# Reordering TensorE's program within the selective-scan stage of a Mamba layer and a memory layer on one core

## The edit

`y_ps` instead of `o_ps` now holds the transposed B for `keep_column`. The fills of pairs 1 and 2 move to the end of the block before, each of the four add-ups stands alone among the fills (that of the last two pairs at the start of the next block), and the projection is issued in single steps. `turn_b` comes after the fill of pair 4 and waits for the gate instead of for the kept projection; the wait for the column moves into the following `turn`. ScalarE turns, keeps and seeds at pair 5 instead of pair 7, after the pair's decays instead of before them, and makes its diagonal tiles in another rhythm. VectorE gates the block before at pair 2 instead of pair 4.

```diff
--- before.py
+++ after.py
@@ -838,7 +838,7 @@
     PAST = [ALL - 4 - ALL, ALL - 1 - ALL, ALL - 2 - ALL] + [n - 3 for n in range(3, ALL - 1)] + [ALL - 3]
     NDIAG = 4 * NS
     AHEAD = 3
-    DIAGS = (1, 1, 1, 2, 2, 1, 1, 0)
+    DIAGS = (2, 1, 2, 1, 1, 0, 1, 1)
 
     with ExitStack() as ctx:
         w = Place(nc, ctx, "sc")
@@ -1067,7 +1067,7 @@
                     act.wait_ge(s_bt, g + 1)
                     if begun(g):
                         act.wait_ge(s_diag, NDIAG * g)
-                    nc.scalar.activation(b_col[:].rearrange("p k n -> p (k n)"), o_ps[:, 0:4 * NS], ACT.Copy).then_inc(s_col, 1)
+                    nc.scalar.activation(b_col[:].rearrange("p k n -> p (k n)"), y_ps[:, 0:4 * NS], ACT.Copy).then_inc(s_col, 1)
 
                 def make_diag(g, u, e):
                     n, k = divmod(e, 4)
@@ -1103,15 +1103,15 @@
                                 keep_state(g, i - 1, p + PAIRS - AHEAD)
                             elif past:
                                 keep_state(g - 1, KD - 1, p + PAIRS - AHEAD)
-                            if p == 3 and i == 0 and more:
-                                keep_column(g + 1)
-                            if p == 7:
+                            decays(g, i, p)
+                            if p == 5:
+                                if i == 0 and more:
+                                    keep_column(g + 1)
                                 if i + 1 < KD:
                                     keep_turned(g, i + 1)
                                 elif more:
                                     keep_turned(g + 1, 0)
                                 write_skip(g, i, i + 1 < KD or more)
-                            decays(g, i, p)
                             if p == 1 and i in (2, 4, 6) and past:
                                 keep_projection(act, g - 1, i // 2 - 1)
                             if p == 1 and i == 0 and len(past) > 1:
@@ -1129,12 +1129,14 @@
 
             @block.tensor
             def _(pe):
-                def turn(g, i):
+                def turn(g, i, column=1):
 
                     pe.wait_ge(s_duz[i % 4], 16 * (KD // 4 * g + i // 4 + 1))
                     before = KD * g + i - 1
                     if begun(before):
                         pe.wait_ge(s_yg, before)
+                    if i == 1:
+                        pe.wait_ge(s_col, column)
                     for k in range(4):
                         done = nc.tensor.matmul(y_ps[:, k * P:k * P + P], duz[:, i % 4, 0, k::4], keep.ident[:], is_transpose=True,
                                                 start=(k == 0), stop=(k == 3))
@@ -1142,12 +1144,12 @@
 
                 def turn_b(g):
                     pe.wait_ge(s_row, 16 * g + 16)
-                    before = KC * (g - 2)
+                    before = KD * (g - 1)
                     if begun(before):
-                        pe.wait_ge(s_o, before)
+                        pe.wait_ge(s_yg, before)
                     pe.sem_inc(s_free, 1)
                     for k in range(4):
-                        done = nc.tensor.transpose(o_ps[:, NS * k:NS * k + NS], b_row[:, k::4], keep.ident[0:NS, 0:NS])
+                        done = nc.tensor.transpose(y_ps[:, NS * k:NS * k + NS], b_row[:, k::4], keep.ident[0:NS, 0:NS])
                     done.then_inc(s_bt, 1)
 
                 def fill(g, u, i, p):
@@ -1186,39 +1188,43 @@
                         follows = i + 1 < KD or more
                         nxt = (g, u, i + 1) if i + 1 < KD else (g + 1, 1 - u, 0)
                         half = 4 * (i % 2)
-                        fill(g, u, i, 1)
-                        fill(g, u, i, 2)
+                        if i:
+                            add_up(g, i - 1, 3)
+                        elif past:
+                            add_up(g - 1, KD - 1, 3)
+                        fill(g, u, i, 3)
+                        fill(g, u, i, 4)
                         if i == 0 and more:
                             turn_b(g + 1)
-                            pe.wait_ge(s_col, g + 2)
                         if past:
-                            project(pe, g - 1, 1 - u, i // 2, half, half + 2)
-                        fill(g, u, i, 3)
-                        fill(g, u, i, 4)
-                        if i:
-                            add_up(g, i - 1, 2)
-                            add_up(g, i - 1, 3)
-                        elif past:
-                            add_up(g - 1, KD - 1, 2)
-                            add_up(g - 1, KD - 1, 3)
+                            project(pe, g - 1, 1 - u, i // 2, half, half + 1)
+                        if follows:
+                            turn(nxt[0], nxt[2], g + 2 if more else g + 1)
+                        if past:
+                            project(pe, g - 1, 1 - u, i // 2, half + 1, half + 2)
                         fill(g, u, i, 5)
+                        add_up(g, i, 0)
                         fill(g, u, i, 6)
-                        if follows:
-                            turn(nxt[0], nxt[2])
+                        add_up(g, i, 1)
+                        fill(g, u, i, 7)
                         if past:
-                            project(pe, g - 1, 1 - u, i // 2, half + 2, half + 4)
-                        fill(g, u, i, 7)
+                            project(pe, g - 1, 1 - u, i // 2, half + 2, half + 3)
                         if follows:
                             fill(*nxt, 0)
-                        add_up(g, i, 0)
-                        add_up(g, i, 1)
+                        if past:
+                            project(pe, g - 1, 1 - u, i // 2, half + 3, half + 4)
+                        if follows:
+                            fill(*nxt, 1)
+                        add_up(g, i, 2)
+                        if follows:
+                            fill(*nxt, 2)
 
                 turn_b(0)
                 pe.wait_ge(s_col, 1)
                 turn(0, 0)
-                fill(0, 0, 0, 0)
+                for p in range(3):
+                    fill(0, 0, 0, p)
                 chunks(pe, body)
-                add_up(NG - 1, KD - 1, 2)
                 add_up(NG - 1, KD - 1, 3)
 
             @block.vector
@@ -1251,9 +1257,9 @@
                     for i in range(KD):
                         for p in range(PAIRS):
                             recur(g, i, p, 0)
-                            if p == 4 and i:
+                            if p == 2 and i:
                                 gate(g, u, i - 1)
-                            elif p == 4 and past:
+                            elif p == 2 and past:
                                 gate(g - 1, 1 - u, KD - 1)
                             recur(g, i, p, 1)
                             if p == 3 and i in (3, 5, 7) and past:
```

## The program it belongs to

```python
def step(h, inp):
    u_t, d_t, b_t, c_t = inp
    dA = jnp.exp(d_t[..., None] * A)
    dBu = (d_t * u_t)[..., None] * b_t[:, None, :]
    h = dA * h + dBu
    y = jnp.einsum('bdn,bn->bd', h, c_t)
    return (h, y)
...
y = y + u * D_skip
y = y * silu(z)
out = y @ out_proj_w.T
...
x = x + layer0(group_norm(x))
x = x + layer1(group_norm(x))
```

## Baseline

| what | value |
|---|---|
| median of 3 runs | 4836.87 us (4832.58 to 4841.66) |
| time of the profiled execution | 4841.66 us |
| its span | 4839.9 us |
| granted TensorE clock, mean of the span | 0.981 |
| TensorE matmul busy | 4542.9 us (94%) |
| VectorE busy | 4098.0 us (85%) |
| ScalarE busy | 2966.9 us (61%) |
| GpSimd busy | 3363.5 us (69%) |
| VectorE scans, 2048 | 2424.4 us busy, mean 1273 ns |
| GpSimd multiplications by C, 1024 | 2388.8 us busy, mean 2376 ns |
| TensorE fills, 32768 instructions | 1045.1 us busy |
| TensorE add-ups, 4096 instructions | 938.2 us busy |

### Its profile

The page is one execution under the profiler, slowest core; times in us unless marked ns, Lnnn a source line. Parts: engine busy times, 40 slices in busy tenths (PEclk is TensorE's granted clock), DMA queues, the critical chain, the costliest instruction groups (busy, mean ns, idle before and its releaser), DMA issues. The chain is left out here.

```text
span 4839.9 us, 120025 instructions
## 1 busy us (share of the span) xinstructions
PE 4542.9 (94%) x47164; PEld 2988.6 (62%) x47164; DVE 4098.0 (85%) x4361; ACT 2966.9 (61%) x6018; POOL 3363.5 (69%) x1679
## 2 busy tenths in 40 slices
PE   6999899995899999999999999999998899999999
PEld 5666666663555555555555555555554688888787
DVE  7888888877999999999999999999997676776432
ACT  2666666665777767767777777677764454553211
POOL 0667677664999999999999999999997222222000
PEclk9999999997999999999999999999999999999999
DMA  4444443435233323332233323332332111111453
GB/s 169 142 151 170 162 146 133 153 125 176 67 98 98 98 84 94 98 98 89 89 99 103 103 81 100 96 98 82 98 100 80 48 70 79 79 78 79 194 205 139
DMA packets 195579, 538.39 MB, mean 111 GB/s; under 512 B 15904, under 2 KB 15920, under 8 KB 186016
## 3 DMA queue, kind: packets, MB, share of 16 engines
q1 hardware_dynamic: 190144, 482.41, 30.1%
q0 software_dynamic: 4960, 49.25, 2.6%
HBM read 329.22 MB, written 202.38 MB: 110 GB/s over the span
## 5 line engine op out<-in xcount | busy, mean ns | idle before, releaser
L1047 POOL TENSOR_TENSOR sc_hc<-sc_hc,sc_c_rep 128x1024 f32<-128x1024 f32 x1024 | 2388.8, 2376 | 147.9 <-ACT sc_state L1060 119.5
L1242 DVE TENSOR_TENSOR_SCAN sc_hc<-l_m,sc_state,sc_ring 128x512 f32<-128x512 f32 x2048 | 2424.4, 1273 | 33.3 <-PE sc_ring L1169 28.0
L1092 ACT ACTIVATE l_m<-l1s_v,l_neg_a 128x512 f32<-128x512 f32 x2048 | 1351.4, 707 | 7.8 <-DMA l1s_v<-spill 7.8
L1169 PEld LDWEIGHTS sc_ring<-sc_diag,l1s_iota 64*64 64x64 f32 x32768 | 899.5, 133 | 476.1 <-issue 474.5
L1169 PE MATMUL sc_ring<-sc_diag,l1s_iota 64*64 64x128 f32 x32768 | 1045.1, 274 | 59.9 <-DVE sc_hc L1242 44.5
L1179 PE MATMUL sc_y_ps<-sc_hc,sc_fold 128*64 128x512 f32 x4096 | 938.2, 600 | 0.0
L1060 ACT ACTIVATE sc_state<-sc_hc 128x2 f32<-128x2 f32 x1024 | 207.1, 202 | 632.1 <-DVE sc_hc L1242 631.5
L1179 PEld LDWEIGHTS sc_y_ps<-sc_hc,sc_fold 128*64 128x64 f32 x4096 | 272.2, 137 | 485.6 <-issue 467.1
L1502 POOL TENSOR_TENSOR l_count<-l_count,as_oh 128x1024 f32<-128x1024 f32 x64 | 182.4, 2851 | 506.9 <-DVE as_oh L1696 506.9
L923 PE MATMUL sc_o_ps<-l_et,l_sums 128*128 128x512 f32 x1024 | 499.4, 613 | 17.1 <-ACT l_count L913 11.9
L71 PE MATMUL fr_mm<-fr_xn_hi,l0f_w_in_hi 128*128 128x512 f32 x1024 | 435.9, 426 | 27.1 <-DVE fr_delta L708 11.8
(11 more groups left out here) (191 smaller groups left out, 6388.5 us busy)
## 6 DMA issues: line engine op xcount, KB each, us to landing
sc_duz<-spill SPq DMA_DIRECT2D x128, 768.0 KB, 6.0
l1s_v<-spill SPq DMA_DIRECT2D x256, 256.0 KB, 3.9
spill<-fr_z SPq DMA_DIRECT2D x64, 512.0 KB, 2.8
spill<-fr_u SPq DMA_DIRECT2D x32, 1024.0 KB, 9.9
spill<-fr_du SPq DMA_DIRECT2D x32, 1024.0 KB, 4.3
spill<-fr_delta SPq DMA_DIRECT2D x32, 1024.0 KB, 6.4
sc_c_rep<-bc SPq DMA_DIRECT2D x128, 256.0 KB, 4.2
soft<-l_et SPq DMA_DIRECT2D x16, 2048.0 KB, 6.2
```

The source lines that it names most:

```text
L1047: nc.gpsimd.tensor_tensor(hc[:, p], hc[:, p], c_rep[:, 2 * q:2 * q + 2, :], ALU.mult).then_inc(s_hp, 1)
L1092: nc.scalar.activation(da[:, p % 4, r, :], delta[:, i % 2, p % 2, :], ACT.Exp, scale=keep.neg_a[:, c:c + 1]).then_inc(s_da, 1)
L1169: done = nc.tensor.matmul(to[:, :, k::4], dut[rows, i % 2, k, HALF * h:HALF * h + HALF], diag[rows, u, 4 * q + c:4 * q + 4:2, k, :], start ...
L1242: nc.vector.tensor_tensor_scan(hc[:, p, r, :], da[:, p % 4, r, :], ring[:, SLOT[at], r::2], state[:, i, 2 * p + r:2 * p + r + 1], ALU.mult ...
```

## On the chip

Change in run time: +1.0%.

| | before | after |
|---|---|---|
| median | 4837.73 us (4832.58 to 4841.66, 4 runs) | 4887.01 us (4878.66 to 4891.94, 4 runs) |
| profiled execution, its span | 4841.66 us, 4839.9 us | 4877.88 us, 4876.2 us |
| granted TensorE clock, mean | 0.981 | 0.984 |

The kernel became slower: ratio 1.0101, 95% interval 1.0083 to 1.0118, about 49 us. The mean clock did not fall, so it is not the clock.

What follows compares the result with a forecast made beforehand. VectorE was taken to set the pace in the selective scan. Recovering 5.4, 4.0 and 8 us, 17.4 us, less 2 us of new gate waits, left about 15 us: 4836.9 to 4822 us, between 4802 and 4846 us 8 times in 10.

Steps and rivals of the forecast that it cites:

- no work is added or removed: Selective scan: same matmuls, scans and copies in another order, so only VectorE's waits, 37.4 us in all, can be won.
- The starts of chunks: Where VectorE's waits sit; fills 1 and 2 issued earlier and single add-ups were to shorten them.
- TensorE's stand of 3.34 us: Within a fill at some chunk starts, TensorE idles for nothing the trace shows; the change was to leave this.
- the 28.0 us that VectorE waited for the ring: VectorE's waits over the scan stage for the ring that TensorE fills; 8 us counted as recovered.
- the 4.0 us of scans held by an add-up: VectorE's waits ahead of a scan held by an add-up; all 4.0 us counted as recovered.
- The waits at the gate: VectorE's waits ahead of the gate, 5.4 us in 14 waits, counted as recovered; 2 us subtracted for new ones.
- 2 us of new waits: At the gate moved from pair 4 to 2, GpSimd and the last add-up have less time; 2 us subtracted.
- The strongest way to the other side: GpSimd late for 128 earlier gates, 0.39 us each: 49 us more, 4886 us; chance of slower by over 0.2%: 0.20.

## Afterwards

### Why the prediction was wrong

**The main cause.** The new order cuts TensorE's work into more runs, that is, groups of matmuls in a row that have one tile form: 14 a block where there were 8, and a cut between forms has a price. A fill alone takes 1.04 us where two in a row take 1.91 us; a block of TensorE's work grows from 19.1 to 20.08 us. VectorE needs 19.64 us a block. So TensorE, which had half a microsecond to spare, becomes the engine that sets the pace, at 0.44 us a block more, 56 us over 128 blocks; the traces show 42.7 us more over the scan stage, as the starts of loop iterations became cheaper. The changed kernel took 4887.01 us against 4837.73 us. With the runs merged again and all else as changed it took 4851.45 us; with the runs cut in the kernel before and nothing else touched it took 4894.47 us, against 4836.1 us for the kernel before on the same chip.

**The step that failed.** The prediction said that no work is added or removed, the same matmuls in another order, so that only waits of VectorE could be won. That puts the cost of TensorE's new order at nothing, as if the duration of a matmul were free of its neighbours; it measured about 1 us a block (19.1 to 20.08 us). The profile before already had the means to see it. Two fills in a row take 1.91 us from start to start, and early in the stage one fill stands alone:

```profile
1173.12 1.10 PE L1169 MATMUL sc_ring<-sc_diag,l1s_iota 64*64 64x128 f32 x32 [0.40 <-DVE sc_hc L1242]
1174.15 0.75 PE L1139 MATMUL sc_y_ps<-keep_ident,sc_duz 128*128 128x128 f32 x4
```

It takes 1174.15 - 1173.12 = 1.03 us, more than half of 1.91 us. And TensorE was 197.01 of 200 us busy in a stretch between two starts of loop iterations. With half a microsecond to spare and six more runs a block, a price of the order of 0.1 us a run was enough to turn the order of the two engines. The prediction named VectorE as the limit and didn't ask how far TensorE was behind it.

**The starts of chunks: right in the main.** It forecast that TensorE's stand of 3.34 us would remain and that the fills placed ahead of it would win back 8 us of the 28.0 us that VectorE waited for the ring, and the 4.0 us of scans held by an add-up. TensorE still stands (2.89 us at one start), the waits for the ring fell by 11.2 us to 16.8 us, and the 4.0 us are gone. But 6.4 us of new waits for ScalarE stand against that, three of about 2 us, so that 9 us were won there and not 12 us. The stretches agree: of 200 us, one with the start of a loop iteration held 199.34 - 191.90 = 7.4 us less of VectorE's work than one without before, and 196.81 - 192.60 = 4.2 us less after.

**The waits at the gate: wrong.** It counted the 5.4 us as recovered, with 2 us of new waits. They became 31.1 us. Part of that is the same cause: in the kernel before with cut runs the gate stayed at pair 4 and still waited 23.8 us. Part goes with the early gate, though no run took it away alone: with TensorE's runs merged again, the gate at pair 2 waited 21.7 us, TensorE waited 49.0 us for GpSimd ahead of the last add-up, and the kernel stayed 15 us (ratio 1.0032, 1.0021 to 1.0044) above before, of which the trace shows 7.1 us within the scan stage.

**The strongest way to the other side: the time right, the mechanism only in part.** It was that GpSimd comes too late for the earlier gate and each gate waits 0.39 us, with 4886 us as the time. Where the changed kernel's gates waited in a steady stretch it was indeed 0.38 us, but only 69 gates waited up to 3560 us, and TensorE, whose sum they waited for, waited for GpSimd only 14 times, 19.2 us in all: in an undisturbed stretch it was busy 199.89 of 200 us. And the kernel before with nothing but cut runs took 4894.47 us without any move of the gate, and merging the changed kernel's runs brought the ratio from 1.0101 down to 1.0032, about 33 us, with the gate where the change had put it. The nearness of 4886 to 4887 us is chance.

**The gate isn't simply too early.** With the gate one pair later the kernel with merged runs took 4905.78 us and the changed one 4961.7 us, ratios of 1.0132 and 1.0238 to the 4844.78 us of the kernel before on that chip. The transposes wait for the gate, ScalarE waits for the transposes (185.4 us in the kernel with merged runs, instead of 16.3 us with the gate at pair 2), and it releases GpSimd only behind them.

### What to carry to other kernels

When matmuls of several tile forms share TensorE and it has little time to spare, read the time of a run by the distance of starts, for a run of one and a run of two, before spreading them evenly: finer interleaving can cost more than the waits that it removes. Add up the block's demand of every engine, not only of the one that sets the pace; with the runner-up 2 to 3% behind, an order that costs it a few per cent turns the ranking. And a wait that shows at an instruction which was moved needn't come from the move: put the move and the cost into separate runs.

### What the runs showed of the hardware

I had not expected the price of a change of tile form, between 64\*64 fills, 128\*64 add-ups and 128\*128 projection steps: 0.17 us for two fills drawn apart, 0.15 us for two add-ups and 0.2 us for two projection steps, at a granted clock of 1.00 in the stretch, which is the 2.4 GHz level. It is not shown as idle time of the matmuls; it shows in the distance of their starts. Between matmuls and transposes of the same form it was absent (2.38 against 2.40 us).
